# Attention and a routed feed-forward layer: PV products and copies shifted by a turn, biases of q and k added by Pool, router casts and up-projections reordered

**Trace summary.** How to read it: one execution, slowest core, us unless ns; L and a number is a source line. 1 busy time by engine, 2 the same in 40 slices (tenths; PEclk the granted TensorE clock), 3 DMA queues, 4 the chain that set the end, 5 groups by cost and what they waited for, 6 DMA issues and landing times.

```text
span 936.4 us, 22240 instructions
## 1 busy us (share of the span) xinstructions
PE 872.4 (93%) x8201; PEld 553.4 (59%) x8201; DVE 852.5 (91%) x1374; ACT 715.8 (76%) x1415; POOL 490.9 (52%) x336
## 2 busy tenths in 40 slices
PE   3899999999999999999999999999987699999995
PEld 1355555555555555555555555555556579999985
DVE  6999999999999999999999999999954489999997
ACT  2599999999999999999999999999983443333330
POOL 2786766777777666776777667777152100000000
PEclk9999999999999999999999999999999799999998
DMA  6343332322232332332232333222111000000000
GB/s 166 111 102 78 69 75 64 70 58 58 59 68 59 75 74 65 63 58 58 58 69 62 69 77 68 60 58 58 36 24 47 1 1 12 13 12 12 12 12 23
DMA packets 60541, 51.82 MB, mean 55 GB/s; under 512 B 42258, under 2 KB 46354, under 8 KB 60306
## 3 DMA queue, kind: packets, MB, share of 16 engines
q1 hardware_dynamic: 60434, 50.41, 24.2%
HBM read 6.08 MB, written 2.10 MB: 9 GB/s over the span
## 4 chain that ended last, share of the span: by engine, by line
PE 46%; issue 27%; DVE 16%; ACT 9%; DMA 1%; SPq 0%; POOL 0%; POOLq 0%; DVEq 0%; ACTq 0%
PE pE L454 17%; PE ring L378 16%; DVE nmax L658 11%; PE pO L406 9%; ACT prob L914 8%; DVE o_sum L666 3%; PE pE L386 1%; PE ring L531 1%; DVE stat L739 1%; PE pE L531 1%; PE pE L392 0%; DMA qk_aug<-qk_aug 0%; DMA xT<-in_xT 0%; PE pE L401 0%; ACT xT L942 0%
## 5 line engine op out<-in xcount | busy, mean ns | idle before, releaser
L658 DVE TENSOR_REDUCE nmax<-ring 128x1 bf16<-128x1024 f32 x512 | 604.0, 1214 | 5.6 <-PE ring L378 5.4
L914 ACT ACTIVATE prob<-pE 128x512 bf16<-128x512 f32 x1024 | 546.5, 615 | 32.8 <-PE pE L454 23.4
L454 PE MATMUL pE<-qk_aug 128*128 128x512 bf16 x1024 | 377.1, 382 | 9.3
L378 PE MATMUL ring<-qk_aug 128*128 128x512 bf16 x1024 | 306.4, 381 | 19.7 <-DMA qk_aug<-qk_rope 6.2
L406 PEld LDWEIGHTS pO<-vt,prob 128*128 128x128 bf16 x4096 | 215.9, 98 | 127.8 <-ACT prob L914 0.6
L406 PE MATMUL pO<-vt,prob 128*128 128x65 bf16 x4096 | 249.7, 193 | 0.4 <-ACT prob L914 0.4
L997 POOL TENSOR_TENSOR qk_rope<-qk_cos,qk_swap 128x1024 bf16<-128x1024 bf16 x62 | 131.5, 2121 | 163.2 <-DMA qk_aug<-qk_aug 136.0
L378 PEld LDWEIGHTS ring<-qk_aug 128*128 128x128 bf16 x1024 | 92.8, 97 | 99.8 <-DVE nmax L658 41.6
L985 POOL TENSOR_TENSOR qk_cos<-qk_raw,cos 128x1024 bf16<-128x1024 bf16 x62 | 131.5, 2122 | 26.1 <-ACT qk_raw L885 13.9
L990 POOL TENSOR_TENSOR qk_swap<-qk_swap,sin 128x1024 bf16<-128x1024 bf16 x62 | 131.6, 2123 | 7.4 <-DMA qk_swap<-qk_raw 7.4
L454 PEld LDWEIGHTS pE<-qk_aug 128*128 128x128 bf16 x1024 | 94.7, 97 | 64.7 <-ACT prob L914 39.1
(11 more groups left out here) (111 smaller groups left out, 777.0 us busy)
## 6 DMA issues: line engine op xcount, KB each, us to landing
qk_swap<-qk_raw SPq DMA_DIRECT2D x128, 128.0 KB, 2.3
qk_aug<-qk_rope SPq DMA_DIRECT2D x128, 128.0 KB, 2.4
out_dram<-arena SPq DMA_DIRECT2D x8, 256.0 KB, 2.3
raw_w<-in_w_upT SPq DMA_DIRECT2D x4, 384.0 KB, 3.6
qk_aug<-nmax_t SPq DMA_DIRECT2D x64, 2.0 KB
xtok<-in_xtok SPq DMA_DIRECT2D x1, 1024.0 KB
qk_aug<-qk_aug SPq DMA_DIRECT2D x62, 2.0 KB, 2.0
xT<-in_xT SPq DMA_DIRECT2D x1, 768.0 KB, 6.0
```

The source lines that it names most:

```text
L378: mm = pe.matmul(ring[:, r, half * 512:half * 512 + 512], q_aug[:, par, h, q * P:q * P + P], k_aug[:, par, h, half * 512:half * 512 + 512] ...
L454: pe.matmul(pE[:, at % SLOTS, :], k_aug[:, par, h, kt * P:kt * P + P], q_aug[:, par, h, qh * HALF:qh * HALF + HALF], start=True, stop=True ...
L658: dve.tensor_reduce(nmax[:, hp, q:q + 1], ring[:, r, :], AX.X, ALU.max, negate=True).then_inc(max_done, 1)
L914: act.activation(prob[:, s % PBUF, :], pE[:, at % SLOTS, :], ACT.Exp, scale=SCALE).then_inc(e_done, 1)
```

**Starting point.**

- median of 3 runs: 940.6 us (940.27 to 941.42)
- the profiled execution: 938.28 us, span 936.4 us
- busy: PE, DVE, ACT, POOL: 872.4, 852.5, 715.8, 490.9 us
- granted TensorE clock, mean: 0.987
- row maxima, L658: x512, 1214 ns each
- exponentials, L914: x1024, 615 ns each
- q and k evacuations, L885: x120, 694 ns each

**Task.**

```python
q = input_embeds @ Wq.T + bq          # x: (4, 1024, 128) bf16; 16 heads of 64
k = input_embeds @ Wk.T + bk
v = input_embeds @ Wv.T + bv
q, k, v = (split_heads(q), split_heads(k), split_heads(v))
q, k = _apply_rope(q, k)
attn = jax.nn.softmax(jnp.einsum('bhqd,bhkd->bhqk', q, k) * scale, axis=-1)
out = jnp.einsum('bhqk,bhkd->bhqd', attn, v)
x = _layernorm(x + out_of_heads @ Wo.T + bo)

shared = jax.nn.silu(xf @ shared_w1.T) * (xf @ shared_w2.T) @ shared_w3.T     # hidden 512
scores = jax.nn.sigmoid(xf @ router_w.T)                                      # 8 experts
_, top_idx = jax.lax.top_k(scores + expert_bias, 2)
mask = jax.nn.one_hot(top_idx, 8).sum(axis=-2)
gates = scores * mask
h1, h2 = jnp.split(jnp.einsum('td,ehd->teh', xf, w12), 2, axis=-1)
h = jax.nn.silu(h1) * h2 * gates[:, :, None]                                  # 128 wide
routed = jnp.einsum('teh,edh->td', h, w3)
return _layernorm(x + shared + routed)
```

**Patch.** Seven things move. (1) The PV products of the turns 0 to 4 are issued at turns 6 and 7 of a half instead of 5, 6 and 7; VectorE's copies of the accumulator and its reciprocals come one row maximum later. (2) ScalarE's wait for `pv_done` ahead of each Exp is left out (the order of TensorE's program implies it). (3) ScalarE evacuates q and k by a plain Copy; Pool adds the bias in place by a two-operation tensor_scalar (`bias`), and both the swap DMAs and the cosine product wait for that; the copies of the bias column are gone. (4) In the output projection three PSUM buffers are used instead of four, and VectorE casts the transposed group G-2, not G-3, in turn G. (5) The first two up-projections of the feed-forward part are issued between the last transposition and the last router products. (6) ScalarE runs a small Silu at the start of the stage, and the gates are 0.5 tanh(x/2) + 0.5 instead of 1/(1 + exp(-x)). (7) The routing has 15 steps instead of 16.

```diff
--- before.py
+++ after.py
@@ -51,7 +51,7 @@
 
 
 
-PV_AT = {5: (0, 1), 6: (2,), 7: (3, 4)}
+PV_AT = {6: (0, 1, 2), 7: (3, 4)}
 PV_LATE = {0: (5,), 1: (6,), 2: (7,)}
 
 
@@ -142,7 +142,6 @@
         bq = sb("bq", [P, PAIRS], BF16)
         bk = sb("bk", [P, PAIRS], BF16)
         bqk = sb("bqk", [P, 2, PAIRS], F32)
-        bcol = sb("bcol", [P, 2], F32)
         bvT = sb("bvT", [P, PAIRS], BF16)
         bo = sb("bo", [1, D], BF16)
         bvb = sb("bvb", [P, PAIRS, P], BF16)
@@ -183,6 +182,7 @@
 
         mv = sb("mv", [P, 2, GT, 2], F32)
         power = sb("power", [P, GT], F32)
+        warm = sb("warm", [P, GT], F32)
         var = sb("var", [P, 2, GT], F32)
         rstd = sb("rstd", [P, 2, GT], F32)
         shift = sb("shift", [P, 2, GT], F32)
@@ -203,9 +203,9 @@
         pO = ctx.enter_context(nc.psum_tensor("pO", [P, 512], F32))
         o_view = pO[:, 0:4 * (DH + 1)].rearrange("p (q c) -> p q c", q=4)
 
-        projected = [ring[:, 0, 0:512], ring[:, 0, 512:1024], ring[:, 1, 0:512], pE[:, 2, :]]
-        flipped = [ring[:, 1, 512:1024], pE[:, 0, :]]
-        row_c = pE[:, 1, 0:D]
+        projected = [ring[:, 0, 0:512], ring[:, 0, 512:1024], ring[:, 1, 0:512]]
+        flipped = [ring[:, 1, 512:1024], pE[:, 2, :]]
+        row_c = pO[:, 0:D]
         logits = pO[:, D:D + NT * NE]
 
         def row_of_max(slot):
@@ -226,7 +226,7 @@
         memz = [sem("zeros_even"), sem("zeros_odd")]
         consts = sem("consts")
         bias_f = sem("bias_f")
-        bcol_done = [sem("bcol_q_done"), sem("bcol_k_done")]
+        biased = [sem("q_biased"), sem("k_biased")]
         score_full = sem("score_full")
         max_done = sem("max_done")
         e_full = sem("e_full")
@@ -259,7 +259,7 @@
         x1t_r = sem("x1t_r")
         x1t_b = sem("x1t_b")
         logit_full = sem("logit_full")
-        eneg_done = sem("eneg_done")
+        tanh_done = sem("tanh_done")
         rt = sem("rt")
         h_full = sem("h_full")
         silu_done = sem("silu_done")
@@ -350,7 +350,7 @@
                 for turn, (kind, half, to) in sorted(odd_products(g).items()):
                     if kind in "qk" and half:
                         sp.wait_ge(rope_done["qk".index(kind)], to - 1)
-                        sp.wait_ge(e_done, entry(g, turn) + 2)
+                        sp.wait_ge(biased["qk".index(kind)], to - 1)
                         swap("qk".index(kind))
                     if kind == "m":
                         sp.wait_ge(e_done, entry(g, turn) + 2)
@@ -556,22 +556,6 @@
                                        start=(part == 0), stop=(part == 2), skip_group_check=True)
                 mm.then_inc(logit_full, 1)
 
-            fixed_row()
-            pe.wait_ge(r_split, 5)
-            for G in range(NG + 3):
-                if G < NG:
-                    b1_proj(G)
-                if 0 <= G - 2 < NG:
-                    x1_tr(G - 2)
-                if G >= 3:
-                    router(G - 3)
-
-
-            pe.wait_ge(w_split, 2)
-            pe.wait_ge(ld_w3, 16)
-            pe.wait_ge(x1t_r, NG)
-            pe.wait_ge(x1t_b, NG)
-
             Y = [pO[:], pE[:, 2, :], ring[:, 1, 512:1024]]
             H = [(pE[:, 0, :], pE[:, 1, :]), (ring[:, 0, 0:512], ring[:, 0, 512:1024])]
 
@@ -587,6 +571,30 @@
                         mm = pe.matmul(H[c % 2][k], (w_hi, w_lo)[part][:, b, :], x1T[:, bass.ts(G, 512)],
                                        start=(part == 0), stop=(part == 1))
                 mm.then_inc(h_full, 1)
+
+            fixed_row()
+            pe.wait_ge(r_split, 5)
+            for G in range(NG):
+                b1_proj(G)
+                if G >= 2:
+                    x1_tr(G - 2)
+                if G >= 3:
+                    router(G - 3)
+            x1_tr(NG - 2)
+            router(NG - 3)
+
+            pe.wait_ge(w_split, 2)
+            pe.wait_ge(x1t_r, 1)
+            ffn_up(0, 0, True)
+            x1_tr(NG - 1)
+            router(NG - 2)
+            ffn_up(0, 1, True)
+            router(NG - 1)
+
+
+            pe.wait_ge(ld_w3, 16)
+            pe.wait_ge(x1t_r, NG)
+            pe.wait_ge(x1t_b, NG)
 
             def ffn_down(G, c, gp, first):
 
@@ -603,7 +611,7 @@
                 mm.then_inc(yp_full, 1)
 
             def ffn_group(G, gp, first=False, second=False):
-                for c in range(NBLK):
+                for c in range(2 if first else 0, NBLK):
                     ffn_up(G, c, first)
                     if not first:
                         if c == 0:
@@ -611,7 +619,7 @@
                         ffn_down(G - 1, c, 1 - gp, second)
 
             ffn_group(0, 0, True)
-            pe.wait_ge(eneg_done, 1)
+            pe.wait_ge(tanh_done, 1)
             ffn_group(1, 1, False, True)
             for i in range(1, NG // 2):
                 ffn_group(i * 2, 0)
@@ -677,11 +685,11 @@
                     m = 8 * g + u + LEAD
                     if m < NB * NH * KT:
                         row_max(m % 2, m // KT % 2, m % KT, m + 1)
-                    if u == 0 and g:
+                    if u == 1 and g:
                         copy_out(g - 1, (g + 1) % 2, 1, False)
-                    if u == 1 and g:
+                    if u == 2 and g:
                         reciprocals(g - 1, (g + 1) % 2)
-                    if u == 4:
+                    if u == 5:
                         copy_out(g, g % 2, 0, g < 2)
             copy_out(NB * NH - 1, 1, 1, False)
             reciprocals(NB * NH - 1, 1)
@@ -740,15 +748,15 @@
                 ins.then_inc(stat_done, 1)
                 moments(G + 1)
 
-            for G in range(NG + 3):
+            for G in range(NG + 2):
                 if G < NG:
                     b1_group(G)
                 if 1 <= G <= NG:
                     if G > 2:
                         dve.wait_ge(x1_done, G - 2)
                     shifts(G)
-                if G >= 3:
-                    x1tb_evac(G - 3)
+                if G >= 2:
+                    x1tb_evac(G - 2)
 
 
             Y = [pO[:], pE[:, 2, :], ring[:, 1, 512:1024]]
@@ -824,20 +832,18 @@
 
             def route(step):
                 if step == 0:
-                    return dve.tensor_scalar(sig1, sig, 1.0, None, ALU.add)
+                    return dve.tensor_scalar(sig, sig1, 0.5, 0.5, ALU.mult, ALU.add)
                 if step == 1:
-                    return dve.reciprocal(sig, sig1)
-                if step == 2:
                     return dve.tensor_tensor(sel, sig, each(ebias[:]), ALU.add)
-                if step == 8:
+                if step == 7:
 
                     return dve.scalar_tensor_tensor(sel, hot1, -LOWEST, sel, ALU.mult, ALU.add)
+                if step == 13:
+                    return dve.tensor_tensor(hot1, hot1, hot2, ALU.add)
                 if step == 14:
-                    return dve.tensor_tensor(hot1, hot1, hot2, ALU.add)
-                if step == 15:
                     return dve.tensor_tensor(gate, hot1, sig, ALU.mult)
 
-                hot, part = (hot1, step - 3) if step < 8 else (hot2, step - 9)
+                hot, part = (hot1, step - 2) if step < 7 else (hot2, step - 8)
                 if part == 0:
                     return dve.tensor_reduce(top, sel, AX.X, ALU.max)
                 if part == 1:
@@ -848,9 +854,9 @@
                     return dve.tensor_reduce(top, marks, AX.X, ALU.max)
                 return dve.tensor_tensor(hot, marks, spread_top(), ALU.is_equal)
 
-            ROUTE_STEPS = 16
+            ROUTE_STEPS = 15
             step = 0
-            dve.wait_ge(eneg_done, 1)
+            dve.wait_ge(tanh_done, 1)
             for c in range(NBLK):
                 up(0, c, 0)
                 for _ in range(2 if c < ROUTE_STEPS - NBLK else 1):
@@ -882,8 +888,8 @@
                                    ACT.Copy).then_inc(e_done, 1)
                 else:
                     k = 0 if kind == "q" else 1
-                    act.activation(qk_raw[:, k, half * 512:half * 512 + 512], pE[:, slot, :], ACT.Identity,
-                                   bias=bcol[:, k:k + 1]).then_inc(e_done, 1)
+                    act.activation(qk_raw[:, k, half * 512:half * 512 + 512], pE[:, slot, :],
+                                   ACT.Copy).then_inc(e_done, 1)
 
 
             act.wait_ge(bias_f, 1)
@@ -908,8 +914,8 @@
                 extra = odd_products(g)
                 for s in range(16):
                     at = entry(g, s)
-                    if g * 16 + s >= PBUF:
-                        act.wait_ge(pv_done, g * 16 + s - PBUF + 1)
+
+
                     act.wait_ge(e_full, at + 1)
                     act.activation(prob[:, s % PBUF, :], pE[:, at % SLOTS, :], ACT.Exp,
                                    scale=SCALE).then_inc(e_done, 1)
@@ -919,7 +925,6 @@
                             k = "qk".index(kind)
                             act.wait_ge(cos_done[k], n - 1)
                             act.wait_ge(swap_in[k], n * 32)
```

(20 more changed lines are left out.)

**Estimate beforehand.** VectorE was taken as the engine with least room in attention. Gains of 11 (copies), 8 (cast), 5 (up-projections, Silu) and 2 us (reciprocal) summed to 26 us, giving 914.5 us, range 902 to 929 us, chance of faster 0.91.

**Outcome.** Faster: a run takes 2.2% less time than it did.

The changed kernel takes 920.26 us (median of 4 runs, 919.54 to 920.72); the kernel before beside it took 940.43 us. The ratio is 0.9783, 95% interval 0.9766 to 0.980: faster by 20.2 us. The profiled execution took 920.72 us, with a span of 918.6 us.

The account below looks back on a forecast made before the run.

Parts of the forecast that it names:

- Later copies: Attention: each accumulator copy follows one more row maximum, removing VectorE's idle 0.32 us a head; counted as 11 us gained.
- ScalarE's bias and the wait per Exp: Attention: ScalarE loses its bias column (0.69 us an evacuation then) and a wait per exponential; helps it follow, no separate gain.
- Biases on Pool: Attention: two passes of about 1.04 us per pair of heads fit Pool's idle time ahead of rope additions; no cost counted.
- the strongest rival: Attention: Pool's pass takes 2.12 us, q swap delays next head's maxima, 40 us lost over 32 pairs, 955 us; slower 0.07.
- the swaps have slack: Attention: Pool's bias passes come ahead of the swaps, which were said to have slack, so no cost was counted.
- Earlier cast: Projection stage: casting a turn earlier saves five router waits of 2 us, less three buffers and lower clock; 8 us gained.
- Up-projections ahead and Silu loaded ahead: Last statistics to first hidden product, 10.6 us: up-projections moved between and Silu table loaded ahead take 5 us off.
- Reciprocal of 1.75 us: Routing steps: this reciprocal disappears; 2 us gained.

**Why the prediction was right in time and wrong in its main cause.**

The kernel went from 940.4 to 920.3 us, faster as forecast, inside 902 to 929 us, and 5.8 us above the 914.5 us named (940.6 - 26 would be 914.6). Two parts of the change make the gain. Letting VectorE cast each transposed group one turn earlier is worth 11 us: with that alone put back the kernel took 931.6 us (ratio 0.990 to the kernel before, against 0.978). Taking the bias of q and k off ScalarE is worth 8.6 us net by the ratios and 6.4 us by the profiled spans: with that alone put back it took 927.4 us (0.9875).

**Later copies, 11 us forecast: the size came by luck, from another cause.** The prediction said that VectorE has least room in attention, since its only idle time, 0.32 us a head, stands ahead of the accumulator copies, and that removing it shortens the heads. The heads did get shorter, 10.498 to 10.290 us, 11.6 us over 57 heads. But with copies and PV products at their old places and all else changed, VectorE idled 12.2 us in 400 us ahead of its copies again, and a head still took 10.317 us, the kernel 920.5 us. So the later copies are worth 0.03 us a head, 1.7 us in all. With only the bias back on ScalarE the head took 10.467 us, though no copy waited: the 0.18 us are the two evacuations of a head, 693 ns with a bias column and 607 ns without, 2 x 0.086 = 0.17 us. By the Trainium skill (ScalarE: Activation LUTs, section "What ACT_TABLE_LOAD costs") each [128,1] pointer operand adds about 93 ns to an ACTIVATE; the traces have 86 ns here. So time taken off ScalarE comes off the head in full; the way is the three PSUM slots that TensorE fills and ScalarE empties. It could have been read before the change, in what waited for whom between 200 and 600 us in the kernel before:

```profile
PEld pE L454 <- ACT prob L914: 23.2, 76, 0.4
PEld ring L378 <- DVE nmax L658: 16.6, 39, 0.4
ACT prob L914 <- PE pE L454: 12.3, 39, 0.3
PEld pE L454 <- ACT qk_raw L885: 9.4, 38, 0.2
PEld pE L386 <- ACT qk_raw L885: 9.4, 38, 0.3
DVE o_sum L666 <- PE pO L406: 7.9, 39, 0.3
```

The columns are us in total, times and the longest. TensorE waited 23.2 + 9.4 + 9.4 = 42 us for ScalarE and 16.6 us for VectorE. The prediction took VectorE (97.0% busy there, TensorE 97.5%, ScalarE 95.1%) as the engine with least room and did not look at this. When the copies' waits went, VectorE's idle time turned up ahead of the row maxima: 9.6 us in 400 us, 15.9 us with the bias on ScalarE.

**ScalarE's bias and the wait per Exp, counted as help only: mis-ranked.** The bias was the larger term of attention. The wait for the PV products, put back alone, cost 0.017 us a head and left the time at 920.4 us.

**Biases on Pool, no cost forecast: wrong at the start.** The pass took 1.12 us and fitted, and the strongest rival (Pool at 2.12 us a pass, maxima late in every pair, 955 us) did not come. But its path exists: in head 0 Pool rotates two products in a row, the k bias comes at 42.7 us, the k swap waits for it, and the maxima of head 1, behind the swap in the same queue, are issued at 45.1 us instead of 39.9 us. TensorE waited 2.70 us for them, and behind that wait the granted clock was 0.86 and then 0.57 over 6 us, where it had been 1.00 before. Head 0 ended 5.85 us later. With the bias on ScalarE this end came at 48.0 us instead of 53.4 us. Issuing the maxima ahead of the swaps in the first two heads put the fifth reciprocal 0.5 to 2.1 us earlier than in the runs with the unchanged order, and the times show no gain (918.1 us); adding the k bias early gave nothing, because the stall came back one head later at 3.2 us. The prediction said that the swaps have slack; that holds for the steady heads and not for the first ones. Part of the 5.85 us varies from run to run: the first Exp of head 0 came 1.4 us later (33.55 against 32.15 us), ahead of any bias pass on Pool, but with ScalarE's PV waits put back, and the start otherwise the same, it came at 32.19 us, and head 0 still ended 4.9 us later than before.

**Earlier cast, 8 us: right in size.** From the first to the last statistics it took 21.8 us instead of 30.9 us, 9.1 us less, and TensorE's idle time ahead of the router products went from 10.7 us to none. The prediction counted a lower clock as a loss here; with less waiting the mean granted clock over these passes rose, from 0.89 to 0.99. The entry into the stage lost 1.3 us at a granted clock of 0.71; five of seven other runs of the new kernel's variants lost nothing there, at 1.00.

**Up-projections ahead and Silu loaded ahead, 5 us: a size that was off.** The distance from the last statistics to the first hidden product was 10.6 us before and after. TensorE waited there 3.3 us for x1, the granted clock was at 0.5 for the next 5 us (1.2 GHz), and each up-projection of about 1.7 us then stood ahead of a transposition or router product on which the gates hang. Without them ahead, at the same course of the clock, Tanh came 2.1 us sooner behind the statistics, the distance was 10.65 us, and the kernel took 919.6 us, no different. In the six other runs that had them ahead the clock stayed higher (0.73 to 0.93 in the second 3 us behind the statistics, 0.50 in these two) and the distance was 9.8 us, so 0.8 us is the most that this part gave. The Silu table was never what was waited for last. In the kernel before:

```profile
742.89 1.28 ACT L960 ACT_TABLE_LOAD   x1
...
744.88 0.60 ACT L960 ACTIVATE prob<-pE 128x512 f32<-128x512 f32 x1 [0.71 <-PE pE L587]
```

After the load ScalarE still waited 0.71 us for the first up-projection. With the load gone and the up-projections not ahead it waited 2.01 us for it, and nothing was gained.

**Reciprocal of 1.75 us, 2 us: right as far as it can be told.** From the first hidden product to the end the profiled execution took 3.2 us less, but the granted clock in the first 5 us was 0.78 before and 1.00 then. In the run with the up-projections not ahead it was 0.79, and the stretch took 1.8 us less than before (936.4 - 745.61 = 190.8 us against 916.8 - 727.81 = 189.0 us), which is the size of the reciprocal. Over all traces of the new kernel and its variants the gain was 1.1 to 3.3 us; no run had the reciprocal alone.

By marks the sum is 6.8 us in attention, 7.8 us in the projection stage with its entry, 0 us and 3.2 us, 17.8 us between the profiled executions. The medians lie 20.2 us apart, as the profiled execution of the changed kernel (920.72 us) was the longest of its four and that of the kernel before (938.28 us) lay 2 us under its median.

What stays open: why a head is no longer though ScalarE has more room. ScalarE's idle time ahead of its exponentials fell from 15.8 us in 400 us (copies at their old places) to 6.2 us, and its busy time rose from 380.1 to 389.6 us with nearly the same head. So ScalarE is not simply the engine that is always busy, and what else is in the chain that paces a head was not tried.

**What to carry to other kernels.**

Where three engines are each above 95% busy (here 97.5, 97.0 and 95.1%), the busy share doesn't name the one whose work paces the loop: read which releases TensorE for longest, and treat idle time elsewhere as slack that only moves when it is filled. When a pass is added on an engine that works in program order, and a DMA waits for it, look at what stands behind that DMA in its queue, and at the first iterations, where the new engine has a backlog, not only at the steady ones. Work moved ahead into a gap has to be weighed against what stands behind it in the same engine's order. Before a microsecond between two traces is put down to a change, compare the granted clock of the stretch, and the same stretch in other runs.

**What the runs showed of the hardware that was not expected.**

- A bias column on ScalarE costs 86 ns an evacuation of 128x512 (693 against 607 ns), and it came out 1:1 in the head. The function changed with it, from Identity to Copy; no run separates the two.
- Pool's tensor_scalar with an add and a multiply over 128x1024 bf16 took 1121 ns, its two-input passes of the same size 2124 ns. The Trainium skill (GPSIMD Engine Reference, section "3.1 Elementwise — side-by-side cycle accounting") puts the price of two-input operations down to a read port that the two inputs share in time; the two durations agree with that.
- After the small Silu at the head of the stage ScalarE ran Tanh and then Silu with no table load between them (730.04 and 730.32 us); before, a load of 1.28 us stood between Exp and Silu.
